# High-part products first, and the last batch's values in another PSUM bank, in a fused perceiver layer

## The diff under test

Within a step, all products that read high parts alone are issued first, and the products with low parts behind them, each set after its own wait: in the projections (`project`), the cross scores, and the cross values. Each matmul is issued as often as before, into the same accumulation. The masks of the self scores go to banks 1, 2, 3 and then 0, with the waits for k and q placed later. The values of the last batch are projected into `bank_s[0]` (free by then) instead of `bank_b[2]`, so that the scores of that batch no longer wait for `v_rest`.

```diff
--- before.py
+++ after.py
@@ -238,10 +238,12 @@
         x1_of = lambda b: x1s[:, b % 2, :]
         low_of = lambda n: (low_dve, low_count(n, "d")) if LOW_BY[n % NPB] == "d" else (low_pool, low_count(n, "p"))
 
+
+        parts = lambda b: [slice(0, D)] if b < NB - 1 else [slice(0, D // 2), slice(D // 2, D)]
+
+        value_bank = lambda b: bank_b[2] if b < NB - 1 else bank_s[0]
         out_bank = lambda b: bank_s[0] if b >= WIDE else bank_b[2]
         expert_bank = lambda b: bank_s[1] if b >= WIDE else bank_b[3]
-
-        parts = lambda b: [slice(0, D)] if b < NB - 1 else [slice(0, D // 2), slice(D // 2, D)]
         every_fourth = lambda ap, j: ap.rearrange("p (g j d) -> p g j d", g=HG, j=4)[:, :, j, :]
 
 
@@ -306,13 +308,15 @@
                     last = eng.transpose(bank[:, i * P:(i + 1) * P], tile, ident[:, :])
                 return last
 
-            def project(bank, w_high, w_low, col):
+            def project(bank, w_high, w_low, col, lows):
                 for c in range(KD):
-                    sh, sl = t_hi[:, c * P:(c + 1) * P], t_lo[:, c * P:(c + 1) * P]
-                    wh, wl = w_high[:, c, col:col + D], w_low[:, c, col:col + D]
-                    eng.matmul(bank[:, :], sh, wh, start=c == 0, stop=False)
-                    eng.matmul(bank[:, :], sh, wl, start=False, stop=False)
-                    last = eng.matmul(bank[:, :], sl, wh, start=False, stop=c == KD - 1)
+                    high = t_hi[:, c * P:(c + 1) * P]
+                    eng.matmul(bank[:, :], high, w_high[:, c, col:col + D], start=c == 0, stop=False)
+                    eng.matmul(bank[:, :], high, w_low[:, c, col:col + D], start=False, stop=False)
+                go.wait_ge(tok_low, lows)
+                for c in range(KD):
+                    last = eng.matmul(bank[:, :], t_lo[:, c * P:(c + 1) * P], w_high[:, c, col:col + D], start=False,
+                                      stop=c == KD - 1)
                 return last
 
             def query(b):
@@ -327,20 +331,22 @@
                 n, (c, half) = b * NPB + i, divmod(i, 2)
                 bank, s = bank_s[c % 2][:, :], n % SPLIT
                 if half == 0:
-                    go.wait_ge(q_low, b + 1)
+                    go.wait_ge(q_high, b + 1)
                     if c >= 2:
                         go.wait_ge(cross_moved, 4 * b + c - 1)
                     elif b:
                         go.wait_ge(probT_low, 4 * b)
+                part = lambda t, j: t[:, s, j * 512:(j + 1) * 512]
+                of_q = lambda q, j: q[:, (2 * half + j) * P:(2 * half + j + 1) * P]
+                go.wait_ge(ctx_high, n + 1)
                 for j in range(2):
-                    kk = 2 * half + j
-                    th, tl = hi[:, s, j * 512:(j + 1) * 512], lo[:, s, j * 512:(j + 1) * 512]
-                    qh, ql = (q[:, kk * P:(kk + 1) * P] for q in (q1_hi, q1_lo))
-                    go.wait_ge(ctx_high, n + 1)
-                    eng.matmul(bank, qh, th, start=kk == 0, stop=False)
-                    eng.matmul(bank, ql, th, start=False, stop=False)
-                    go.wait_ge(*low_of(n))
-                    last = eng.matmul(bank, qh, tl, start=False, stop=kk == 3)
+                    eng.matmul(bank, of_q(q1_hi, j), part(hi, j), start=half == 0 and j == 0, stop=False)
+                go.wait_ge(q_low, b + 1)
+                for j in range(2):
+                    eng.matmul(bank, of_q(q1_lo, j), part(hi, j), start=False, stop=False)
+                go.wait_ge(*low_of(n))
+                for j in range(2):
+                    last = eng.matmul(bank, of_q(q1_hi, j), part(lo, j), start=False, stop=half == 1 and j == 1)
                 last.then_inc(spent, 1)
 
             def turn_prob(k):
@@ -354,19 +360,21 @@
                 b, i = divmod(k, NPT)
                 n, (g, half) = b * NPB + NPT + i, divmod(i, 2)
                 s = n % SPLIT
-                if half == 0:
-                    go.wait_ge(probT_low, 4 * b + g + 1)
-                    if b and g == 0:
-                        go.wait_ge(crossed, b)
+                part = lambda t, u: t[:, s, u * 512:(u + 1) * 512]
+                of_p = lambda p, u: p[:, g % 2, (2 * half + u) * P:(2 * half + u + 1) * P]
+                go.wait_ge(probT_high, 4 * b + g + 1)
+                if b and g == 0:
+                    go.wait_ge(crossed, b)
+                go.wait_ge(ctx_high, n + 1)
                 for u in range(2):
-                    tile = 2 * half + u
-                    vh, vl = hi[:, s, u * 512:(u + 1) * 512], lo[:, s, u * 512:(u + 1) * 512]
-                    ph, pl = (p[:, g % 2, tile * P:(tile + 1) * P] for p in (pT_hi, pT_lo))
-                    go.wait_ge(ctx_high, n + 1)
-                    eng.matmul(bank_o[:, :], ph, vh, start=g == 0 and tile == 0, stop=False)
-                    eng.matmul(bank_o[:, :], pl, vh, start=False, stop=False)
-                    go.wait_ge(*low_of(n))
-                    last = eng.matmul(bank_o[:, :], ph, vl, start=False, stop=g == NCH - 1 and tile == 3)
+                    eng.matmul(bank_o[:, :], of_p(pT_hi, u), part(hi, u), start=i == 0 and u == 0, stop=False)
+                go.wait_ge(*low_of(n))
+                for u in range(2):
+                    eng.matmul(bank_o[:, :], of_p(pT_hi, u), part(lo, u), start=False, stop=False)
+                go.wait_ge(probT_low, 4 * b + g + 1)
+                for u in range(2):
+                    last = eng.matmul(bank_o[:, :], of_p(pT_lo, u), part(hi, u), start=False,
+                                      stop=i == NPT - 1 and u == 1)
                 last.then_inc(spent, 1)
 
             def fold(n):
@@ -391,7 +399,7 @@
             def project_in(k):
                 b, j = divmod(k, 3)
                 if j == 0:
-                    go.wait_ge(tok_low, 2 * b + 1)
+                    go.wait_ge(tok_high, 2 * b + 1)
                     go.wait_ge(w_low, 12)
                 if b:
                     if j < 2:
@@ -400,7 +408,10 @@
                         go.wait_ge(y_moved, 4 * (b - 1) + 3)
                     else:
                         go.wait_ge(attended, b)
-                project(bank_b[j], w_hi, w_lo, j * D).then_inc(projected, 1)
+                if b == NB - 1 and j == 2:
+                    go.wait_ge(attended, b)
+                    go.wait_ge(probT_low, 4 * NB)
+                project(bank_b[j] if j < 2 else value_bank(b), w_hi, w_lo, j * D, 2 * b + 1).then_inc(projected, 1)
 
             def turn_roped(k):
                 b, j = divmod(k, 2)
@@ -412,17 +423,19 @@
 
             def self_scores(b):
                 go.wait_ge(mask_ready, 2)
-                go.wait_ge(kT_ready, b + 1)
-                go.wait_ge(qT_ready, b + 1)
                 go.wait_ge(rope_parts, 2 * b + 2)
-                go.wait_ge(v_rest, b + 1)
+                if b < NB - 1:
+                    go.wait_ge(v_rest, b + 1)
                 if b > WIDE:
                     go.wait_ge(y_moved, 4 * b)
                 elif b:
                     go.wait_ge(summed, b)
-                for j in range(4):
+                for j in (1, 2, 3, 0):
+                    if j == 0:
+                        go.wait_ge(kT_ready, b + 1)
                     eng.matmul(bank_b[j][:, :].rearrange("p (g t) -> p g t", g=HG), ident_b[:, :],
                                mask_b[:, :].unsqueeze(1).to_broadcast([P, HG, T]), start=True, stop=False)
+                go.wait_ge(qT_ready, b + 1)
                 for g in range(HG):
                     cols = slice(g * T, (g + 1) * T)
                     for j in range(4):
@@ -454,15 +467,16 @@
                 transpose4(bank_t[:, :], chunks(y)).then_inc(y_turned, 1)
 
             def project_out(b):
-                go.wait_ge(tok_low, 2 * b + 2)
+                go.wait_ge(tok_high, 2 * b + 2)
                 go.wait_ge(w_low, 14)
                 if b >= WIDE:
                     go.wait_ge(probT_low, 4 * NB)
                     if b > WIDE:
                         go.wait_ge(attended, b)
+                        go.wait_ge(v_rest, b + 1)
                 else:
                     go.wait_ge(y_moved, 4 * b + 3)
-                project(out_bank(b), wc_hi, wc_lo, 0).then_inc(attended_raw, 1)
+                project(out_bank(b), wc_hi, wc_lo, 0, 2 * b + 2).then_inc(attended_raw, 1)
 
             def turn_third(b):
                 go.wait_ge(normed_third, b + 1)
@@ -578,7 +592,7 @@
                 go.wait_ge(projected, 3 * b + 3)
                 if b:
                     go.wait_ge(self_valued, 4 * b)
-                eng.activation(part(2), heads(bank_b[2][:, :]), ACT.Copy).then_inc(v_top, 1)
+                eng.activation(part(2), heads(value_bank(b)[:, :]), ACT.Copy).then_inc(v_top, 1)
 
             def value_middle(b):
                 go.wait_ge(v_rest, b + 1)
@@ -780,7 +794,7 @@
                 go.wait_ge(v_top, b + 1)
                 if b:
                     go.wait_ge(v_low, b)
```

(2 more changed lines are left out.)

## The computation

```python
x = x + xattn(layernorm(x), ctx)      # x (16,128,512), ctx (16,2048,512): softmax(q @ ctx.T) @ ctx
x = x + attn(layernorm(x))            # 16 heads, causal; q, k, v = (x @ W_down) @ W_up, rope on half of q and k; y @ Wc
x = x + ffn(layernorm(x))             # per batch: 2 of 8 experts by the first token, (x @ A.T) @ B.T, weighted
```

## The kernel as it stood

| what | before |
|---|---|
| median of 3 runs | 809.1 us (808.9 to 811.4) |
| the profiled execution | 808.47 us, its span 806.4 us |
| TensorE (PE) busy | 776.2 us, 96% of the span |
| VectorE (DVE) busy | 652.4 us, 81% |
| ScalarE (ACT) busy | 518.5 us, 64% |
| GpSimd (POOL) busy | 264.9 us, 33% |
| matmuls of the three products, L340 to L343 and L366 to L369 | 256 each, 0.39 to 0.43 us each by the profile |
| granted TensorE clock | 0.998 of full speed |

### One profiled run, no edit

One profiled execution on the slowest core, in us unless ns is written; L12 is line 12 of the kernel. 1 busy time (PEld: TensorE's weight loads), 2 busy tenths in 40 slices (PEclk: granted clock), 3 DMA queues, 4 the chain that ended last, 5 costly groups with the idle time before them and its releaser, 6 DMA issues.

```text
span 806.4 us, 13743 instructions
## 1 busy us (share of the span) xinstructions
PE 776.2 (96%) x4866; PEld 629.3 (78%) x4866; DVE 652.4 (81%) x1330; ACT 518.5 (64%) x959; POOL 264.9 (33%) x182
## 2 busy tenths in 40 slices
PE   8999999999999999999999999999999999999987
PEld 7987787878878787887878787787878777777766
DVE  5567897979889797988889797988979789778662
ACT  5554947568494856759495766948486584848340
POOL 2223324342333334332424334143243423324120
PEclk9999999999999999999999999999999999999999
DMA  9885667575757676575856667575766655736011
GB/s 351 286 305 217 202 226 223 181 223 161 238 179 238 186 216 221 162 241 172 245 173 231 206 181 237 159 222 185 240 197 208 211 168 198 248 108 194 1 27 53
DMA packets 63588, 159.65 MB, mean 198 GB/s; under 512 B 22305, under 2 KB 22817, under 8 KB 63521
## 3 DMA queue, kind: packets, MB, share of 16 engines
q1 hardware_dynamic: 62480, 158.10, 61.1%
q10 hardware_dynamic: 1040, 0.69, 0.3%
HBM read 154.57 MB, written 4.19 MB: 197 GB/s over the span
## 4 chain that ended last, share of the span: by engine, by line
PE 82%; DVE 9%; ACT 5%; issue 2%; DMA 1%; POOL 0%; DVEq 0%; SPq 0%
PE bank_self L313 7%; PE bank_self L315 7%; PE bank_self L314 7%; PE bank_scores L343 7%; PE bank_scores L340 7%; PE bank_scores L341 7%; PE bank_cross_out L366 6%; PE bank_cross_out L369 6%; PE bank_cross_out L367 6%; PE bank_self L306 4%; PE bank_transposed L306 4%; PE bank_scores L306 3%; PE bank_self L430 2%; PE bank_self L380 2%; PE bank_self L424 2%
## 5 line engine op out<-in xcount | busy, mean ns | idle before, releaser
L524 ACT ACTIVATE ctx_high<-ctx_raw 128x1024 fp32r<-128x1024 f32 x256 | 268.5, 1081 | 34.3 <-PE bank_scores L343 20.9
L905 POOL TENSOR_TENSOR ctx_low<-ctx_raw,ctx_high 128x1024 fp32r<-128x1024 f32 x64 | 162.9, 2546 | 316.2 <-ACT ctx_high L524 316.1
L679 DVE TENSOR_TENSOR ctx_low<-ctx_raw,ctx_high 128x1024 fp32r<-128x1024 f32 x192 | 237.9, 1249 | 13.8 <-ACT ctx_high L524 13.6
L366 PE MATMUL bank_cross_out<-ctx_high,cross_probT_high 128*128 128x512 f32 x256 | 109.3, 427 | 10.2 <-DVE cross_probT_low L727 10.0
L340 PE MATMUL bank_scores<-ctx_high,cross_qT_high 128*128 128x512 f32 x256 | 107.5, 420 | 0.0
L369 PE MATMUL bank_cross_out<-ctx_low,cross_probT_high 128*128 128x512 f32 x256 | 101.0, 395 | 0.0
L367 PE MATMUL bank_cross_out<-ctx_high,cross_probT_low 128*128 128x512 f32 x256 | 100.4, 392 | 0.0
L343 PE MATMUL bank_scores<-ctx_low,cross_qT_high 128*128 128x512 f32 x256 | 100.4, 392 | 0.0
L341 PE MATMUL bank_scores<-ctx_high,cross_qT_low 128*128 128x512 f32 x256 | 100.0, 390 | 0.0
L313 PE MATMUL bank_self<-wqkv_high,tokensT_high 128*128 128x512 f32 x192 | 76.4, 398 | 0.5 <-DVE tokensT_low L763 0.5
L606 ACT ACTIVATE self_scores<-bank_self,self_max 128x128 f32<-128x128 f32 x256 | 73.4, 422 | 2.5 <-DVE self_max L790 2.5
(11 more groups left out here) (132 smaller groups left out, 1530.6 us busy)
## 6 DMA issues: line engine op xcount, KB each, us to landing
ctx_raw<-ctxT SPq DMA_DIRECT2D x128, 512.0 KB, 4.0
ctx_raw<-ctxN SPq DMA_DIRECT2D x128, 512.0 KB, 4.4
ctx_raw<-wdT SPq DMA_DIRECT2D x12, 512.0 KB, 5.5
x_in<-x SPq DMA_DIRECT2D x16, 256.0 KB, 5.4
expert_A<-expA SPq DMA_DIRECT2D x31, 128.0 KB, 3.2
expert_B<-expB SPq DMA_DIRECT2D x31, 128.0 KB, 3.0
out<-x_normed_third SPq DMA_DIRECT2D x15, 256.0 KB, 5.3
ctx_raw<-wc SPq DMA_DIRECT2D x2, 512.0 KB, 6.6
```

The lines of the kernel that those rows point to most:

```text
L366: eng.matmul(bank_o[:, :], ph, vh, start=g == 0 and tile == 0, stop=False)
L524: eng.activation(hi[:, n % SPLIT, :], raw[:, slot, :], ACT.Copy).then_inc(ctx_high, 1)
L679: eng.tensor_tensor(lo[:, n % SPLIT, :], raw[:, C_PLACE[n] % RAW, :], f32(hi[:, n % SPLIT, :]), ALU.subtract).then_inc(low_dve, 1)
L905: eng.tensor_tensor(lo[:, n % SPLIT, :], raw[:, C_PLACE[n] % RAW, :], f32(hi[:, n % SPLIT, :]), ALU.subtract).then_inc(low_pool, 1)
```

## Forecast, written ahead of the run

The prediction took TensorE to bound the kernel. Gains of 8.3 us at the cross values and about 1.8 us in the last batch made 10.1 us; less 1 us taken back, 809.1 - 9.1 gave 800.0 us, range 796.5 to 805.5.

## Timing with the edit

Run time stayed within half a per cent, down by 0.43%.

| | before | after |
|---|---|---|
| median, 8 runs each | 809.0 us | 805.7 us |
| ratio, 95% interval | | 0.9957 (0.9941 to 0.9973) |
| the profiled execution, its span | 808.47 us, 806.4 us | 805.65 us, 803.9 us |
| first cross output of VectorE (end of the start-up) | 63.2 us | 64.4 us |
| from the first to the last cross output | 693.8 us | 692.4 us |

The cross output is the instruction on VectorE that closes the cross attention of a batch (`cross_out`, `x<-bank_cross_out`), so it divides the run into batches. In all eight profiles of this study the start-up before the first of them took between 61.0 and 64.5 us without an order by kernel; the stretches behind it are compared for that reason.

The account below looks back on a forecast made before the run.

Parts of the forecast that it names:

- TensorE bounds the kernel: Whole run: TensorE is busy 776.2 of 806.4 us, so reordering can give back about 30 us of idle time at most.
- The term of 8.3 us: Cross values: starting on the high probabilities saves up to 0.69 us at each of 12 waits, 8.3 us in all.
- The take-back: TensorE reaches transposes waiting for ScalarE or VectorE sooner; with VectorE having only 19% to spare, 1 us is taken back.
- The last batch: With nothing beside it to hide waits, shorter waits at projection, output projection and score masks there gain about 1.8 us.
- The 0.5 us waits for the low tokens: Last batch: the projection's 0.5 us wait for the low tokens goes, and a similar 0.5 us at the output projection.
- the values' residue: Last batch: most of the score masks' 1.0 us wait for it goes; k becomes the last wait, for one bank's mask.
- The fear of mid-step waits: 112 new waits inside steps might each break the stream, 0.34 instead of 0.24 us, costing 11.2 us and ending at 811.2.

## Afterwards

### Why the prediction failed on the size: the removed wait had a path beside it that was as long

- **The forecast was 800.0 us (796.5 to 805.5), faster; measured were 805.7 us against 809.0.** The direction was right. The gain was 3.3 us and not 9, and 805.7 us lies just outside the range.
- **The step that failed: "TensorE bounds the kernel", and so 12 waits of up to 0.69 us are 8.3 us of time, of which 1 us is taken back.** The term of 8.3 us came to nothing that the runs can tell from 0. The waits themselves went as told: TensorE's 10.0 us of waits for the low part of the cross probabilities became 1.6 us of waits for the high part. But the stretch of a steady batch from the first transposes of the cross probabilities to the value piece behind the last self transposes takes 11.30 us before and 11.30 us after. Before, its chain runs over the low probabilities and then TensorE; after, over ScalarE, whose list from the high probabilities (227.64 us in that batch) to the last exponentials of the self scores (237.61 us) ends just ahead of the transposes that need them (237.65 us). ScalarE waits only once in that stretch, 0.2 us at its start, before and after the change. TensorE busy for 96% of the whole run hid that ScalarE was busy 14.84 of 15.80 us in this part of a batch.
- **Where the lead went.** In that batch TensorE started the first value product 0.72 us sooner, counted from the transposes that open the stretch. It lost 0.24 us of this at the first self transposes, which wait for ScalarE's exponentials, some 0.3 us at the first self value, which waits for VectorE's low self probabilities, and 0.1 us at the last self transposes, which wait for exponentials again; 0.01 us was left.
- **The main cause, shown alone: the new order of the cross values, put by itself into the kernel before, took 808.93 us, ratio 0.9999 (0.9982 to 1.0016).** With all the rest of the change and the old order of the values, the kernel took 805.38 us, ratio 0.9958, though its 10.0 us of waits were back. So the removed wait is worth nothing here, to within the interval of about 1.5 us to either side, where 8.3 us were forecast; the measured gain is that of the other parts, most of all of the last batch.
- **That ScalarE and VectorE stand beside TensorE was shown by lightening them.** With the copies of the self probabilities cut to one column on both, the same change lowered a steady batch from 46.07 to 45.71 us; uncut, from 46.23 to 46.20. In the changed kernel, cutting VectorE's copy alone left the batch at 46.20 us, cutting ScalarE's alone gave 45.93, both 45.71. So in the steady batch ScalarE's list is the first limit and VectorE's lies close behind it: in the changed kernel the self values wait for VectorE's low probabilities. Over the whole run cutting ScalarE's copy alone did not help (693.3 us from the first to the last cross output, 692.4 us uncut), as two later batches grew by 1.6 and 2.0 us; why is open.
- **The take-back was named, but sized by the wrong engine and too small.** The prediction expected TensorE to reach transposes sooner that wait for ScalarE or VectorE, and sized this by VectorE's 19% of free time over the run. ScalarE, 64% busy over the run, was the one without room in that stretch, and practically the whole 8.3 us went back, not 1 us.
- **The last batch came about as forecast, and with it the right direction: 1.8 us were told, 2.3 us measured** (49.4 to 47.1 us from the last cross output to the end). The 0.5 us waits for the low tokens went at both projections, and the values' residue no longer holds the masks. Before, in the last batch (the chain: start us, length us, what):

```profile
771.64 0.62 ACT v_parts L581
772.29 0.70 DVE residue L783
772.99 0.25 issue
773.24 1.02 PE bank_self L424 x4
774.26 1.15 PE bank_self L430 x32
```

After:

```profile
770.75 0.52 PE bank_self L308 x4
771.28 0.65 PE bank_self L436 x3
771.92 0.04 issue
771.97 0.39 PE bank_self L436
772.35 1.15 PE bank_self L443 x32
```

  Three masks are done while ScalarE copies k, and only the fourth waits for it. The scores start 15.61 us after the last cross output (756.74 to 772.35) instead of 17.26 us (757.00 to 774.26); of the other 0.6 us, 0.5 us are the wait that went at the output projection.
- **The fear of mid-step waits, up to 11.2 us for waits that break the stream inside a step, was rightly left aside:** the order of the values alone, with 64 more such waits, did not lengthen the run, and in the changed kernel a product behind such a wait starts 0.23 us after the one ahead of it, as the others do.
- **A gain that the forecast left out:** between the cross outputs of batches 13 and 14 (counted from 0) the time fell by 0.5 us (47.61 to 47.10 us). With everything but the cross values changed it fell too (47.08 us), with the cross values alone it did not (47.58 us). The wait for the low tokens at the output projection went there: in the run with everything but the cross values its first product starts 2.14 us after the cross output instead of 2.54 us, TensorE is 0.5 us ahead at the end of that projection, and keeps this to the next cross output. The wait itself counted 0.2 us.
- **What stays open:** from the first to the last cross output the change gained 1.4 us by one profile of each kernel; the 0.9 us besides the 0.5 us above are spread over the batches, 0.2 us at most in one, and were not traced to a cause. Also, how much of the 0.36 us per batch could be had without cutting work, by another order of ScalarE's and VectorE's lists, was not tried.

### What to carry to other kernels

Before a wait is counted as time, follow the other chains from the same starting point to the next place where the engines meet: here TensorE's path was 11.30 us with the wait, and ScalarE's the same without it. Take the busy shares of the stretch in which the wait lies and not of the whole run, and see whether another engine works through its list there without a pause. Where a batch has no neighbour to overlap with, as the last one here, removed waits counted in full: 2.0 us of them went, and 2.3 us were gained.

### What was not expected of the hardware

Two engines' lists had come to nearly the same length. In the kernel before, TensorE lost 0.9 us to the low probabilities at the start of the stretch and still stood 0.16 us for ScalarE's exponentials at its end (eight transposes in 1.03 us, and in 0.87 us with the copies of the self probabilities cut). So a wait of 0.7 to 0.9 us was worth nothing. The chain of the kernel before, which names TensorE alone from 228.15 us to the end of that stretch, doesn't show the second path beside it; ScalarE's own waits do, 0.2 us in 11.3 us.
